# A state-space loop on TensorE: two sets of small products in two groups each, between the dense parts of the shared experts' units

**Profile.** How to read it: one execution, slowest core, us unless ns; L and a number is a source line. 1 busy time by engine, 2 the same in 40 slices (tenths; PEclk the granted TensorE clock), 3 DMA queues, 4 the chain that set the end, 5 groups by cost and what they waited for, 6 DMA issues and landing times. The chain is left out here.

```text
span 1546.9 us, 20785 instructions
## 1 busy us (share of the span) xinstructions
PE 1468.2 (95%) x8080; PEld 1103.2 (71%) x8080; DVE 715.1 (46%) x1454; ACT 382.0 (25%) x788; POOL 295.2 (19%) x408
## 2 busy tenths in 40 slices
PE   8899999997888999999999899999999999999998
PEld 4456666685776778787776677677787887878776
DVE  0245444559988767757775524721211212112124
ACT  1111122255444434343432111001111111111110
POOL 1011111215344242514142201240000000000003
PEclk9999999998798999999999899999999999999999
DMA  9632238200000121121232129835866858677635
GB/s 370 267 117 110 110 131 330 71 1 18 24 8 7 35 69 59 51 69 61 62 103 80 61 64 335 305 137 182 290 249 245 292 199 294 228 266 273 221 141 163
DMA packets 129869, 235.72 MB, mean 152 GB/s; under 512 B 8202, under 2 KB 40970, under 8 KB 125188
## 3 DMA queue, kind: packets, MB, share of 16 engines
q1 hardware_dynamic: 121828, 214.21, 38.9%
q0 software_dynamic: 4864, 15.21, 2.8%
q10 hardware_dynamic: 3104, 5.31, 0.9%
HBM read 217.34 MB, written 18.94 MB: 153 GB/s over the span
## 5 line engine op out<-in xcount | busy, mean ns | idle before, releaser
L2233 PEld LDWEIGHTS psC<-C_hTs,C_w 128*128 128x128 f32 x1536 | 209.3, 190 | 6.7 <-issue 6.7
L2233 PE MATMUL psC<-C_hTs,C_w 128*128 128x160 f32 x1536 | 212.1, 300 | 0.0
L2439 DVE TENSOR_TENSOR C_hTs<-C_sl,psC 128x160 f32<-128x160 f32 x128 | 41.2, 322 | 208.6 <-ACT C_sl L2309 208.6
L2241 PE MATMUL psC<-C_w,C_hTs 128*128 128x512 f32 x256 | 114.1, 598 | 0.9 <-DVE C_hTs L2439 0.8
L1089 PE MATMUL psAB<-arena,w_in_a 128*128 128x128 f32 x768 | 108.8, 278 | 5.0 <-ACT arena L1330 5.0
L2162 POOL DMA_INDIRECT C_gathered<-expert_rows,C_slot_i x16 | 16.7, 1046 | 477.5 <-DMA expert_rows<-C_gathered 472.9
L2309 ACT ACTIVATE C_sl<-psC 128x160 f32<-128x160 f32 x128 | 38.9, 304 | 266.1 <-PE psC L2233 193.3
L1089 PEld LDWEIGHTS psAB<-arena,w_in_a 128*128 128x128 f32 x768 | 97.7, 194 | 8.3 <-ACT arena L1410 5.1
L338 PEld LDWEIGHTS psAB<-arena 128*128 128x128 f32 x768 | 88.1, 192 | 14.1 <-issue 7.1
L338 PE MATMUL psAB<-arena 128*128 128x128 f32 x768 | 92.6, 278 | 2.1 <-ACT arena L519 1.5
L2241 PEld LDWEIGHTS psC<-C_w,C_hTs 128*128 128x128 f32 x256 | 47.3, 190 | 55.6 <-issue 54.6
(11 more groups left out here) (275 smaller groups left out, 2444.8 us busy)
## 6 DMA issues: line engine op xcount, KB each, us to landing
C_w<-in_ew SPq DMA_DIRECT2D x48, 1024.0 KB, 9.5
C_w<-in_ew SPq DMA_DIRECT2D x16, 2048.0 KB, 10.9
arena<-in_sw SPq DMA_DIRECT2D x96, 256.0 KB, 3.3
arena<-in_ctxT SPq DMA_DIRECT2D x16, 1024.0 KB, 7.0
arena<-in_ctx SPq DMA_DIRECT2D x16, 1024.0 KB, 7.0
w_in_a<-in_ew SPq DMA_DIRECT2D x16, 1024.0 KB, 7.2
C_w<-in_sw SPq DMA_DIRECT2D x8, 1024.0 KB, 16.4
C_w<-in_sw SPq DMA_DIRECT2D x3, 2048.0 KB, 13.6
```

Of the source, the lines that this page charges most:

```text
L2233: mm = nc.tensor.matmul(ps[:, 2 + m % 3, a * CAP:(a + 1) * CAP], w_of(q, a, k, m), xsT[q][:, k, :], start=(k == 0), stop=(k == KD - 1))
L2241: mm = nc.tensor.matmul(ps[:, 5 + q, :], eT[q][:, m, 0:P], w2[q][:, m, :], start=(m == 0), stop=(m == MH - 1))
L2439: nc.vector.tensor_tensor(eT[q][:, m, :], sl[m % 2][:, 0:CAP], ps[:, 2 + m % 3, CAP:2 * CAP], ALU.mult).then_inc(s_e, 1)
```

**Timings so far.**

| | us |
|---|---|
| time, median of 3 runs (1548.7 to 1550.29) | 1548.79 |
| the profiled execution's own time | 1548.76 |
| its span | 1546.9 |
| TensorE matmul busy | 1468.2 (95%) |
| VectorE busy | 715.1 (46%) |
| ScalarE busy | 382.0 (25%) |
| GpSimd busy | 295.2 (19%) |

**Computes.**

```python
proj = xc @ W_xproj
dt_raw, Bm, Cm = proj[..., :16], proj[..., 16:32], proj[..., 32:]
dt = softplus(dt_raw @ W_dt + b_dt)            # "time steps": 1024 channels from 16 inputs
...
def step(state, inp):                          # scan over the 64 positions of a sequence
    x_t, dt_t, dec_t, B_t, C_t = inp
    state = state * dec_t[..., None] + (dt_t * x_t)[..., None] * B_t[:, None, None, :]
    y_t = jnp.einsum('bhdn,bn->bhd', state, C_t)
    return (state, y_t)
...
shared = jax.vmap(lambda w1, w3, w2: silu(flat @ w1) * (flat @ w3) @ w2)(sw1, sw3, sw2)
out = out + shared.mean(0)
```

**Modification.** The pair products go in two groups of 4, and the time step products in two groups of 4. Where a unit of the shared experts lies next in the step (places 3 and 4), the unit's down product now runs first, then the first group, then the unit's up products with a = 0, then the second group, then those with a = 1. Before, all the small products ran ahead of the unit. Where a step has no unit in the place (steps 0 and 1), the order stays as it was.

```diff
--- before.py
+++ after.py
@@ -1116,7 +1116,10 @@
             nc.tensor.matmul(ps[:, bt_bank(t), 0:NS], bT, c["ident"][0:NS, 0:NS], start=True,
                              stop=True).then_inc(s_bt_mm, 1)
 
-        def time_steps(t):
+        def time_steps(t, ms=range(MC)):
+            if 0 not in ms:
+                time_step_products(t, ms)
+                return
             pe.wait_ge(s_pr, 3 * t + 2)
             if t < 2:
 
@@ -1125,12 +1128,19 @@
             if t == 1:
 
                 pe.wait_ge(s_cbw, 1)
-            for m in range(MC):
+            time_step_products(t, ms)
+
+        def time_step_products(t, ms):
+            for m in ms:
                 mm = nc.tensor.matmul(ps[:, B_DT + m // 4, (m % 4) * P:(m % 4 + 1) * P], w_dt[:, m * P:(m + 1) * P],
                                       dtr, start=True, stop=True)
-            mm.then_inc(s_dt_mm, 1)
-
-        def pairs(t):
+            if MC - 1 in ms:
+                mm.then_inc(s_dt_mm, 1)
+
+        def pairs(t, js=range(Q)):
+            if 0 not in js:
+                pair_products(t, js)
+                return
             pe.wait_ge(s_pr, 3 * t + 3)
 
             nc.tensor.matmul(ps[:, cr_bank(t), 0:P], c["rep_state"][:].rearrange("n k m -> n (k m)"), cTt,
@@ -1141,11 +1151,15 @@
             elif t < NT - 1:
 
                 input_evicted(t + 1, 1)
-            for j in range(Q):
+            pair_products(t, js)
+
+        def pair_products(t, js):
+            for j in js:
                 pe.wait_ge(s_cb, 8 * t + j + 1)
                 mm = nc.tensor.matmul(ps[:, B_CB + j // 4, (j % 4) * P:(j % 4 + 1) * P], c["ones"][0:NS, :],
                                       cb[:, j, :], start=True, stop=True)
-            mm.then_inc(s_cb_mm, 1)
+            if Q - 1 in js:
+                mm.then_inc(s_cb_mm, 1)
 
 
         def left_at_chunk_end(t):
@@ -1251,14 +1265,19 @@
                                       start=(n % UN == 0), stop=(n % UN == UN - 1))
             mm.then_inc(s_dn, 1)
 
-        def shared(t, place):
+        def shared(t, place, between=None):
             n = unit.get((t, place))
             if n is None:
+                if between:
+                    between(0)
+                    between(1)
                 return
             if n > 0:
                 shared_down(n - 1)
             pe.wait_ge(s_w13r[n % 2], 32 * (n // 2 + 1))
             for a in range(2):
+                if between:
+                    between(a)
                 for k in range(KD):
                     mm = nc.tensor.matmul(ps[:, B_UP, a * PT:(a + 1) * PT], w13r[n % 2][:, a, k, :],
                                           xfp[n // UN][:, k, :], start=(k == 0), stop=(k == KD - 1))
@@ -1278,15 +1297,20 @@
             states_transposed(t)
             shared(t, 2)
             from_states(t)
-            if more:
-                pairs(t + 1)
-            shared(t, 3)
+
+            def half_the_pairs(a):
+                pairs(t + 1, range(Q * a // 2, Q * (a + 1) // 2))
+
+            def half_the_time_steps(a):
+                if a == 0:
+                    pe.wait_ge(s_cbw, t + 2)
+                time_steps(t + 2, range(MC * a // 2, MC * (a + 1) // 2))
+
+            shared(t, 3, half_the_pairs if more else None)
             mean(t, q)
             if more2:
                 projection_x(t + 2, q)
-                pe.wait_ge(s_cbw, t + 2)
-                time_steps(t + 2)
-            shared(t, 4)
+            shared(t, 4, half_the_time_steps if more2 else None)
             output(t, q)
             shared(t, 5)
             if more2:
```

**Predicted.** The prediction took TensorE to bound the kernel in these steps. Its terms, 1548.8 - 14.4 + 1 = 1535.4 us, were rounded down for a longer drop in step 6 to 1534.5 us, range 1529 to 1545 us.

**Effect.** Run time went down by 0.75%.

The changed kernel takes 1537.18 us (median of 4 runs, 1536.63 to 1538.14), the kernel before 1548.74 us beside it (4 runs, 1546.76 to 1550.29). The ratio is 0.9925, 95% interval 0.9913 to 0.9936: 11.6 us or 0.75% faster. The profiled executions have spans of 1536.3 and 1546.9 us, so the traces have 10.6 us of it to explain.

What follows compares the result with a forecast made beforehand.

Steps and rivals of the forecast that it cites:

- TensorE bounds these steps, so what it gains is gained: In steps 2 to 6, TensorE is what bounds the kernel: busy for 58.92 of 60 us between 620 and 680 us.
- Each fall costs 1.84 us: Slow dense products behind each sparse run cost 1.84 us; 1.8 us taken for eight of nine places, 14.4 us.
- Halves of 1.46 us are on the harmless side: Longest sparse piece drops from 2.4 to about 1.46 us; 0.8 us idle gaps precede full-speed products, 1.9 us gaps slow ones.
- The sum: 14.4 us won and 1 us lost, and 0.9 us for step 6: Whole kernel: 1548.8 - 14.4 + 1 = 1535.4 us, rounded down to 1534.5 us for a longer drop in step 6.
- 1 us of new waits from the later pair weights: Pair weights ready about 4 us later delay ScalarE's convolution output and VectorE's first in-chunk product; 1 us taken back.

**Why the prediction was right, and where it missed.**

Call a place the stretch of a step that holds one set of small products, the pairs or the time steps, together with the down and up products of the unit beside them. Nine places lie in steps 2 to 6, five with pairs and four with time steps.

The main cause: before, TensorE's clock fell to about half (granted clock 0.53 over 2 us, the 1.2 GHz level) behind eight of the nine runs of products that use 16 or 17 of its 128 partitions, and the dense products that followed paid 1.7 us each time, 3.3 us in step 6. After the change it falls behind none. That is shown from both sides: with the order of before untouched, but constants on all 128 partitions as the operands in those runs, the kernel took 1531.8 us against 1549.3 and no fall was left; and the falls, 8 before and 0 after, are 15.1 us of the shorter places. The split takes back 5.0 us of it. What isn't separated is the number of partitions from the values on them, which became constants.

This fits the Trainium skill, "TensorE: Matmul & The Clock Gate", Part 1: the clock is gated by how busy the array has lately been, between 1.2 and 2.4 GHz. In the traces here, an instruction on the engine at every moment was not enough to keep the clock up. The window of the kernel before that ends just ahead of the fall (the stretch, then its length and the busy times of PE, PEld, DVE, ACT and POOL, the granted clock, DMA):

```profile
606.00:608.00 2.00, 2.00 (x17) 1.87 (x17) 1.97 (x2) 0.43 (x2) 1.69 (x3) 1.00 0.05 17
```

TensorE is busy for 2.00 of 2.00 us there, for the most part with products on 16 partitions, and in the next 2 us the granted clock is 0.53.

Point by point:

- *TensorE bounds these steps, so what it gains is gained.* Right. The nine places are 10.2 us shorter and the span 10.6 us, and VectorE's and ScalarE's busy time changed by less than 0.5 us.
- *Each fall costs 1.84 us; at 1.8 us each, eight of them cost 14.4 us, and the one in step 6 some 0.9 us more.* Near in the sum, by two errors that offset each other: by the length of a place a fall cost 1.66 to 1.70 us in seven of them, less than the 1.84 us added up from overlapping durations, and 3.3 us in step 6, more than allowed for; 15.1 us in all.
- *Halves of 1.46 us are on the harmless side.* Right for the changed kernel, with no fall in nine places, but the reason given, the length of the sparse piece, is not what carries it. With the runs moved behind the down product and left whole at 2.2 us, eight places of nine stayed at full clock and the kernel took 1536.2 us; with the runs split and not moved, the clock fell in two places of nine behind only 1.3 us of sparse work, as long as the first half of the pairs in the changed kernel, and it took 1538.0 us. Either way less sparse work lies close together, but that this is the reason isn't shown, and which part does more isn't separated by the times, since the intervals of the three kernels overlap.
- *The sum: 14.4 us won and 1 us lost, and 0.9 us for step 6.* It had no term for the split itself, and this is the step that missed. An unsplit pair place at full clock is 7.47 us, a split one 8.01 us, and a time step place 7.59 us (in a kernel that changed the pairs alone) and 8.15 to 8.16 us: 0.54 to 0.57 us for two further changes between 128 and 16 partitions together with the new order, nine times, 5.0 us. Left whole but moved, a pair place is 7.62 us, so 0.39 us of it is the split. With the small products cut into four groups of two it is another 0.78 us per place, and the kernel is back at 1547.6 us. The weight loads of the changed kernel, step 3, point to where it goes:

```profile
609.93 1.59 PEld L1282 LDWEIGHTS psAB<-xfp,arena 128*128 128x128 f32 x8
611.86 0.96 PEld L1159 LDWEIGHTS psAB<-arena,ones 16*128 16x128 f32 x8 [0.33 <-issue]
612.94 1.59 PEld L1282 LDWEIGHTS psAB<-xfp,arena 128*128 128x128 f32 x8
614.56 1.97 PEld L1223 LDWEIGHTS psAB<-arena,ones_over_c 128*128 128x128 f32 x16
```

  The 16-partition weights of the second group are loaded at 611.86 us, the moment at which their first product starts, after the load path has been idle for 0.33 us, and the 128-partition weights behind them at 612.94 us again start together with their product. From 128 partitions to 128, the loads of the mean product start at 614.56 us, 0.21 us ahead of it. The Trainium skill, "TensorEngine Tiling (Array Packing)", Key Properties, has it that a change of tiling mode drains TensorE. If 16 or 17 rows are another mode than 128, which no run here shows, each change would cost such a gap; the 0.39 us for two changes would fit.
- *1 us of new waits from the later pair weights.* Didn't come: all five pair places are 8.01 us long, so nothing waits there, and TensorE's idle time fell by 2.7 us. A wait did come when the weights became later still: with four groups TensorE waited 0.62 us for ScalarE's convolution output in each of four steps.

15.12 - 4.95 = 10.17 us in the places, with small shifts elsewhere 10.6 us of span and 11.6 us of time, against 14.3 us forecast. The forecast came this close in part by luck: it left out 5.0 us and was only 2.7 us off, because the 1 us of waits didn't come and the time fell by 1.4 us more than the places did. One part of that is a slow stretch of 1.7 us outside the places, in step 6, that went too. Outside the places step 1 is 0.9 us longer and step 2 1.4 us, with a wait of 2.88 us for VectorE where there were 1.89 us. The split can't be the reason, since up to that wait the instructions run in the order of before; the same 2.88 us stand in the trace of the kernel whose only change was wider products from the states, all of them behind that wait. Why this stretch differs from one execution to another stays open.

What stays open is when exactly a sparse run brings the clock down. In the kernel with the time steps left as before, two of its four unchanged time step runs were followed by a fall and two weren't; with wider products from the states, three of four were. So a run left as it was escapes now and then, and the count in one trace is partly chance. Against that, the kernels with all runs moved and split, in two groups or in four, and the one with 128-partition operands have no fall in 27 places.

**What to carry to other kernels.**

Read TensorE's granted clock in windows of 2 us, not over the span: here a busy share of 98% hid a loss of 1.7 us behind each of seven short runs of products on few partitions, and of 3.3 us behind an eighth. Put dense products directly ahead of such a run: here that kept the clock up in eight places of nine, for 0.15 to 0.18 us a place (7.62 against 7.47 us, 7.77 against 7.59 us). Cut the run only if that isn't enough, since each further pair of changes between 128 and 16 partitions cost 0.4 us. To find what such runs cost before rearranging anything, feed them full-height constants once: the 1531.8 us measured that way is an estimate of the most that a rearrangement can win on the clock, as long as it doesn't change the waits.

**What was not expected of the hardware.**

- Products on 16 partitions took about the same time as on 128 (1.95 and 2.05 us for eight) and kept the engine busy without a gap, yet the clock fell behind eight of nine runs of small products; on 128 partitions in the same spots it fell behind none of nine.
- The same sparse run with the same neighbours was followed by a fall in one step and not in the next (3.37 us and 1.98 us for the same down product, 73 us apart).
- Going once more from 128 partitions to 16 and back inside a dense stretch cost 0.39 us, though the weight loads on 16 partitions took as long as before (0.96 us for eight, 1.86 us for sixteen).
